# Graph attention layers without POOL and with combined weights; bias, ring slots and dispatch of the last layers moved

## The edit

- In the attention layers the products of the feature weights with the attention vectors are made first, on TensorE (`al_x`, `ar_x`), so that the rows and the destination terms come from the normalised input itself; the transposed features are no longer made.
- `far` now holds -1e30 or the logarithm of the edge count, and the exponential yields the weight times the count; POOL takes no part any more. ScalarE adds the destination term while it copies a group out of PSUM; VectorE does the leaky step, the addition of `far` and the maximum. Of the three turned heads of a group ScalarE copies two and VectorE one.
- The attention weights are put in place before the products of the layer ahead have ended; the end of the layer is done by halves of the features, with half of the next statistics between them.
- The bias of the third graph layer opens its PSUM groups.
- The eight units of the last layer use six slots in the order 5, 0, 1, 2, 4, 3, 5, 0, not 5, 0, 1, 2, 5, 0, 1, 2.
- The tokens of the last layer are gathered ahead of the branch between sparse and dense, with a one-hot over all 512 places that is made from one number per token.

```diff
 
 
+LAST_SLOTS = (RING + 1, 0, 1, 2, RING, RING - 1, RING + 1, 0)
+
...
         return (RING + at, turn) if at < SPARE else (at - SPARE, EARLY_TURNS + turn)
-    turn, at = divmod(u - U_E3, RING)
-    return (RING + 1, WIDE_TURNS + turn) if at == 0 else (at - 1, EARLY_TURNS + WIDE_TURNS + turn)
+    at, again = LAST_SLOTS[u - U_E3], LAST_SLOTS[:u - U_E3].count(LAST_SLOTS[u - U_E3])
+    return at, (EARLY_TURNS if at < RING else 0) + WIDE_TURNS + again
 
 
...
+
+
+        def copied(n, h):
+            g, q = divmod(n * HEADS + h, HG)
+            return (sem("wT_a"), 2 * g + q + 1) if q < 2 else (sem("wT_v"), g + 1)
 
...
+                if slot == OVW:
+                    sp.wait_ge(sem("out_taken"), 1)
                 sp.dma_start(slot_tile(slot), weights[u]).then_inc(sem(f"slot{slot}_full"), 16)
             sp.wait_ge(sem("result"), 1)
...
 
-            def gat(n):
-                for gi in range(HEADS // HG):
-                    g.wait_ge(sem("att_exp"), n * (HEADS // HG) + gi + 1)
-                    g.tensor_tensor(att(gi), att(gi), cN[:, :, :].unsqueeze(1).to_broadcast([P, HG, NH, N]),
-                                    ALU.mult).then_inc(sem("att_ready"), 1)
-
-            gat(0)
...
+            def product_N(w, act, begun=False):
                 for h in range(NH):
                     for j in range(2):
                         o = ps[:, 4 + 2 * h + j, 0:HD]
                         for k in range(KD):
                             last = mm(o, act[:, k, h * P:(h + 1) * P], w[:, k * D + j * HD:k * D + (j + 1) * HD],
-                                      start=k == 0, stop=k == KD - 1 and bias is None)
-                        if bias is not None:
-                            last = mm(o, ones[0:1, :], bias[:, j * HD:(j + 1) * HD], start=False, stop=True)
+                                      start=k == 0 and not begun, stop=k == KD - 1, skip_group_check=begun)
                 return last
+
+            def bias_N(bias):
+                for h in range(NH):
+                    for j in range(2):
+                        mm(ps[:, 4 + 2 * h + j, 0:HD], ones[0:1, :], bias[:, j * HD:(j + 1) * HD],
+                           start=True, stop=False, skip_group_check=True)
 
             def layernorm_T(n):
...
             def gat(n, lnidx):
+                pe.wait_ge(sem("gat_w"), n + 1)
+                nc.tensor.transpose(ps[:, 3, 0:P], bd[:, 0, :], ident[:, :]).then_inc(sem("bd_turn"), 1)
+                pe.wait_ge(sem("bdT_ready"), n + 1)
+                mm(ps[:, 3, P:P + 4 * KD], bdT, alr, start=True, stop=True).then_inc(sem("alr_done"), 1)
                 layernorm_T(lnidx)
                 normalised(lnidx)
-                pe.wait_ge(sem("gat_w"), n + 1)
-                for k in range(KD):
-                    last = mm(feat(0)[:, k, :], bd[:, 0, :], xT[:, k, :], start=True, stop=True)
-                last.then_inc(sem("ftT_done"), 1)
+                pe.wait_ge(sem("alr_ready"), n + 1)
+                for h in range(NH):
+                    for k in range(KD):
+                        last = mm(ps[:, 3, h * HEADS + 2 * k:h * HEADS + 2 * k + 2], xT[:, k, h * P:(h + 1) * P],
+                                  ar_x[:, k, :], start=True, stop=True)
+                last.then_inc(sem("a2_done"), 1)
 
                 def natural(i, s):
...
 
                 def rows(gi):
-
+                    if gi:
+                        pe.wait_ge(sem("arow_taken"), n * (HEADS // HG) + gi)
                     for q in range(HG):
                         h = gi * HG + q
                         last = mm(ps[:, q // 2, (q % 2) * N:(q % 2 + 1) * N],
-                                  al[:, h // 2, h % 2:h % 2 + 1].to_broadcast([P, P]), hT[:, h // 2, :],
+                                  al_x[:, h // 2, h % 2:h % 2 + 1].to_broadcast([P, P]), xT[:, h // 2, :],
                                   start=True, stop=True)
                     last.then_inc(sem("arow_done"), 1)
 
+                rows(0)
                 natural(0, "ft")
-                pe.wait_ge(sem("ftT_ready"), n + 1)
-                for h in range(NH):
-                    for k in range(KD):
-                        last = mm(ps[:, 3, h * HEADS + 2 * k:h * HEADS + 2 * k + 2], hT[:, k, h * P:(h + 1) * P],
-                                  ar[:, k, :], start=True, stop=True)
-                last.then_inc(sem("a2_done"), 1)
-                rows(0)
+                rows(1)
                 pe.wait_ge(sem("ft_ready"), n + 1)
                 natural(1, "res")
+                rows(2)
                 pe.wait_ge(sem("a2_ready"), n + 1)
...
-                    M = n * HEADS + h
                     if h >= 2:
-                        pe.wait_ge(sem("wT_ready"), M - 1)
...
 
-                for gi in range(1, HEADS // HG):
-                    pe.wait_ge(sem("arow_taken"), n * (HEADS // HG) + gi)
-                    rows(gi)
                 for gi in range(HEADS // HG):
                     G = n * (HEADS // HG) + gi
-                    pe.wait_ge(sem("att_ready"), G + 1)
+                    if gi == 1:
+                        rows(3)
+                    pe.wait_ge(sem("att_exp"), G + 1)
                     h = gi * HG
                     turn(h)
...
 
+            pe.wait_ge(sem("out_taken"), 1)
+            bias_N(rw1[:, 0:D])
             pe.wait_ge(sem("ln_xn"), NH * 7)
             for k in range(KD):
...
             arrived(U_L3G)
-            last = product_N(unit(U_L3G), hT, rw1[:, 0:D])
+            last = product_N(unit(U_L3G), hT, True)
             used(U_L3G, last)
...
             positions()
+
+            pe.wait_ge(sem("onehot3_ready"), 1)
+            for k in range(KD):
+                if k >= 2:
+                    pe.wait_ge(sem("xsel_odd" if k % 2 else "xsel_even"), KD // 2 + k // 2)
+                for h in range(NH):
+                    last = mm(ps[:, k % 2, :], xn[:, h, k * P:(k + 1) * P], p3f[:, h, :],
+                              start=h == 0, stop=h == NH - 1)
+                last.then_inc(sem("xsel_done"), 1)
+            pe.wait_ge(sem("xsel_even"), KD)
+            pe.wait_ge(sem("xsel_odd"), KD)
 
             def sparse3():
...
             take_turned(0)
+            act.wait_ge(sem("counts_ready"), 3)
+            A(cN[:, :, :], cN[:, :, :], ACT.Ln).then_inc(sem("log_ready"), 1)
 
             for r in range(2):
...
             def gat(n, lnidx):
+                act.wait_ge(sem("bd_turn"), n + 1)
+                A(bdT, ps[:, 3, 0:P], ACT.Copy).then_inc(sem("bdT_ready"), 1)
+                act.wait_ge(sem("alr_done"), n + 1)
+                A(alr_x, ps[:, 3, P:P + 4 * KD], ACT.Copy).then_inc(sem("alr_ready"), 1)
                 layernorm(lnidx)
-                act.wait_ge(sem("ftT_done"), n + 1)
-                A(hT[:, :, :], feat(0), ACT.Copy).then_inc(sem("ftT_ready"), 1)
+                NG = HEADS // HG
+
+                def destinations(gi):
+                    act.wait_ge(sem("arow_done"), n * NG + gi + 1)
+                    rows = ps[:, 0:2, :].rearrange("p a (b n) -> p (a b) n", b=2)
+                    for q in range(HG):
+                        for dh in range(NH):
+                            h = gi * HG + q
+                            last = A(att(gi)[:, q, dh, :], rows[:, q, :], ACT.Identity, bias=a2[:, dh, h:h + 1])
+                    last.then_inc(sem("arow_taken"), 1)
+
+                def exponential(gi):
+                    act.wait_ge(sem("hmax_ready"), n * NG + gi + 1)
+                    for q in range(HG):
+                        for dh in range(NH):
+                            last = A(att(gi)[:, q, dh, :], att(gi)[:, q, dh, :], ACT.Exp,
...
+                                     bias=hm[:, gi % 2, 1, q, dh:dh + 1])
+                    last.then_inc(sem("att_exp"), 1)
+
+                def copy_turned(gi):
+                    for h in range(gi * HG, gi * HG + 2):
+                        act.wait_ge(sem("wT_done"), n * HEADS + h + 1)
+                        if h >= 2:
+                            act.wait_ge(sem("head_done"), n * HEADS + h - 1)
+                        A(att_T(h).rearrange("p a b -> p (a b)"), ps[:, 2 + h % 2, :], ACT.Copy
+                          ).then_inc(sem("wT_a"), 1)
+
+                act.wait_ge(sem("a2_ready"), n + 1)
+                destinations(0)
                 act.wait_ge(sem("ft_done"), n + 1)
-                act.wait_ge(sem("gat_w"), n + 1)
                 for h in range(NH):
                     last = A(ft1[:, h, :, 0:HE].rearrange("p (a b) e -> p a b e", a=2),
                              nat(h).rearrange("p a (b e) -> p a b e", e=HE), ACT.Copy)
                 last.then_inc(sem("ft_ready"), 1)
-
-                def exponential(gi):
...
-                NG = HEADS // HG
+                destinations(1)
                 act.wait_ge(sem("res_done"), n + 1)
                 A(view(qflat, 0, 2 * NH, HD), ps[:, 4:8, 0:HD], ACT.Copy).then_inc(sem("res_ready"), 1)
```

(159 more changed lines are left out.)

28 lines of the change are left out of this document (7 added, 21 removed).

## The computation

```python
def _layernorm(x, axis=-1, eps=1e-05):
    m = jnp.mean(x, axis=axis, keepdims=True)
    v = jnp.var(x, axis=axis, keepdims=True)
    return (x - m) / jnp.sqrt(v + eps)
...
        src, dst = (edge_index[0], edge_index[1])
        h = jax.nn.relu(_rgcn(x, W_rel1, W_root1, b1, src, dst, edge_type))
        h = _gate(h, query_embs, Wg, bg, Wq, bq)
        h = jax.nn.relu(_rgcn(h, W_rel2, W_root2, b2, src, dst, edge_type))
        h = _gate(h, query_embs, Wg, bg, Wq, bq)
...
        # _L1_gnn_ref; _L2_gnn_ref computes the same with its own weights
        hh = h.reshape(n, H, D)
        ft = jnp.einsum('nhd,ed->nhe', hh, W_fc)
        a1 = jnp.einsum('nhd,hd->nh', ft, attn_l)
        a2 = jnp.einsum('nhd,hd->nh', ft, attn_r)
        e = jax.nn.leaky_relu(a1[src] + a2[dst], negative_slope=NEG_SLOPE)
        m = jax.ops.segment_max(e, dst, num_segments=n)
        ee = jnp.exp(e - m[dst])
        denom = jax.ops.segment_sum(ee, dst, num_segments=n)
        alpha = ee / denom[dst]
        agg = jax.ops.segment_sum(alpha[:, :, None] * ft[src], dst, num_segments=n)
        res = jnp.einsum('nhd,ed->nhe', hh, W_res)
        return jax.nn.relu((res + agg).reshape(n, H * D))
...
        # _L3_gnn_ref
        norm = deg_inv_sqrt[src] * deg_inv_sqrt[dst]
        h = x @ W
        msg = h[src] * norm[:, None]
        out = jax.ops.segment_sum(msg, dst, num_segments=n)
        return out + b
...
        # _L3_ffn_ref, top 1 of 8 experts
        h = jax.nn.relu(x @ Wi_e) @ Wo_e
        return (acc + w_e[:, None] * h, None)
...
    x = x + _L0_gnn_ref(_layernorm(x), ...)      # relational graph layer with gates
    x = x + _L0_ffn_ref(_layernorm(x)[None], L0_ffn_weight)[0]
    x = x + _L1_gnn_ref(_layernorm(x), ..., src, dst)   # attention, 12 heads of 64
    x = x + _L1_ffn_ref(_layernorm(x)[None], ...)[0]    # 16 experts and a shared one
    x = x + _L2_gnn_ref(_layernorm(x), src, dst, ...)   # attention, 12 heads of 64
    x = x + _L2_ffn_ref(_layernorm(x)[None], ...)[0]    # top 2 of 8 experts
    x = x + _L3_gnn_ref(_layernorm(x), edge_index, L3_gnn_W, L3_gnn_b)
    x = x + _L3_ffn_ref(_layernorm(x)[None], ...)[0]
```

## The kernel as it stood

| what | value |
|---|---|
| median of 3 runs | 2578.51 us (2575.18 to 2581.4) |
| the profiled execution | 2569.63 us, its span 2568.0 us |
| mean granted TensorE clock of the span | 0.884 of full speed |
| first attention layer, 678.60 to 754.90 us of the span | PE busy 44.79 us, DVE 47.59, ACT 25.19, POOL 13.73; DMA share 0.07; clock 0.77 |
| second attention layer, 1886.60 to 1965.40 us | PE busy 44.77 us, DVE 48.47, ACT 25.19, POOL 13.72; DMA share 0.00; clock 0.72 |
| 16 experts, 814.00 to 1880.00 us | PE busy 695.80 us; DMA share 1.00, 423 GB/s |
| last two layers, 2431.00 to 2568.00 us | PE busy 99.23 us; DMA share 0.28; clock 0.84 |

### Profiler output for the unedited kernel

How to read it: one execution, slowest core, us unless ns; L and a number is a source line. 1 busy time by engine, 2 the same in 40 slices (tenths; PEclk the granted TensorE clock), 3 DMA queues, 4 the chain that set the end, 5 groups by cost and what they waited for, 6 DMA issues and landing times.

```text
span 2568.0 us, 33388 instructions
## 1 busy us (share of the span) xinstructions
PE 1979.2 (77%) x14586; PEld 1067.9 (42%) x14586; DVE 544.1 (21%) x930; ACT 510.1 (20%) x932; POOL 289.1 (11%) x381
## 2 busy tenths in 40 slices
PE   9999999999668656657767766565657779899777
PEld 5753377335455222223333422222236437365343
DVE  6037710674364000000000000000043300000111
ACT  0059710893230000000000000000022111111100
POOL 1227700672020000000000000000001000000000
PEclk9999999999779777788888887788777799999979
DMA  5520022000504999999999999999920699897903
GB/s 191 135 111 1 1 111 111 1 1 1 221 1 157 429 429 429 429 430 428 429 427 429 427 430 427 413 428 427 427 111 1 253 428 375 346 415 307 391 29 160
DMA packets 80343, 686.66 MB, mean 267 GB/s; under 512 B 42953, under 2 KB 42953, under 8 KB 43346
## 3 DMA queue, kind: packets, MB, share of 16 engines
q1 hardware_dynamic: 80210, 684.67, 64.4%
HBM read 683.86 MB, written 0.79 MB: 267 GB/s over the span
## 4 chain that ended last, share of the span: by engine, by line
PE 47%; DMA 33%; ACT 9%; DVE 7%; issue 2%; SPq 1%; POOL 0%; DVEq 0%; ACTq 0%; POOLq 0%
DMA ring<-in_weights 18%; DMA late<-in_weights 15%; PE ps L627 8%; ACT ps L1477 5%; PE ps L996 4%; PE ps L1007 3%; PE ps L1199 3%; PE ps L762 3%; PE ps L1175 3%; PE ps L935 3%; PE ps L1159 2%; PE ps L1216 2%; ACT late L1452 2%; PE ps L776 1%; PE ps L639 1%
## 5 line engine op out<-in xcount | busy, mean ns | idle before, releaser
L996 PE MATMUL ps<-ring,scratch 128*32 128x256 f32 x3120 | 240.9, 456 | 162.4 <-DMA ring<-in_weights 162.4
L1783 DVE TENSOR_TENSOR scratch<-ps,qTs 128x1024 f32<-128x1024 f32 x192 | 231.1, 1222 | 203.2 <-ACT ps L1477 201.2
L996 PEld LDWEIGHTS ps<-ring,scratch 128*32 128x32 f32 x3120 | 105.8, 126 | 292.8 <-DMA ring<-in_weights 207.3
L1906 DVE TENSOR_TENSOR scratch<-scratch,ps 128x128 f32<-128x128 f32 x96 | 27.7, 288 | 916.0 <-ACT scratch L1560 916.0
L1477 ACT ACTIVATE ps<-ps,bgr 128x1024 f32<-128x1024 f32 x192 | 204.9, 1084 | 30.3 <-PE ps L762 28.8
L762 PE MATMUL ps<-late 64*128 64x512 f32 x768 | 199.4, 624 | 10.9 <-DVE scratch L1783 9.8
L996 PE MATMUL ps<-late,scratch 128*32 128x256 f32 x1488 | 121.2, 476 | 77.1 <-DMA late<-in_weights 66.5
L1560 ACT ACTIVATE scratch<-ps 128x128 f32<-128x128 f32 x96 | 26.6, 278 | 756.7 <-PE ps L996 756.7
L537 POOL TENSOR_TENSOR scratch<-scratch 128x512 f32<-128x512 f32 x96 | 121.8, 1269 | 301.1 <-DVE scratch L1783 294.9
L1007 PE MATMUL ps<-ring,scratch 128*32 128x384 f32 x1040 | 135.4, 623 | 23.9 <-ACT scratch L1562 23.9
L517 POOL TENSOR_TENSOR late<-late,mask 32x256 f32<-32x256 f32 x192 | 113.6, 607 | 61.8 <-ACT late L1426 53.8
(11 more groups left out here) (327 smaller groups left out, 2459.0 us busy)
## 6 DMA issues: line engine op xcount, KB each, us to landing
ring<-in_weights SPq DMA_DIRECT2D x198, 2304.0 KB, 21.1
late<-in_weights SPq DMA_DIRECT2D x90, 2304.0 KB, 20.5
qTs<-in_qT SPq DMA_DIRECT2D x32, 96.0 KB, 3.1
x<-in_x SPq DMA_DIRECT2D x1, 768.0 KB, 4.6
out<-x SPq DMA_DIRECT2D x1, 768.0 KB, 3.3
sm<-in_small SPq DMA_DIRECT2D x1, 347.0 KB, 5.2
bgr<-in_small SPq DMA_DIRECT2D x16, 0.8 KB
scratch<-in_edges SPq DMA_DIRECT2D x1, 51.0 KB, 2.0
```

Source lines behind the costliest of these rows:

```text
L996: last = mm(ps[32 * j:32 * j + 32, 0, 0:2 * P], xe[par][:, 3 * part + kk, :], unit(u)[:, b:b + 2 * P], start=part == 0 and kk == 0, stop=p ...
L1783: tt(prod(c)[:, bs, :, :], ps[:, b:b + 2, :].rearrange("p a (i n) -> p a i n", n=NB), q_re[:, c % 4, c // 4, :].rearrange("p (b i) -> p b ...
```

## Expected

Serial attention layers, paced by VectorE, and the expert weight stream, unable to restart until they end, were taken as the bound. Savings of 39 + 3.4 + 8 = 50 us gave 2528 us, range 2518 to 2542.

## Measured

New time over old: 0.9921, so faster.

| what | before | after |
|---|---|---|
| median of 15 runs each | 2575.86 us (2565.77 to 2586.64) | 2560.92 us (2545.55 to 2567.53) |
| ratio to before, 95% interval | | 0.9921 [0.9905, 0.9937] |
| the profiled execution, its span | 2569.63 us, 2568.0 us | 2549.09 us, 2547.5 us |

By the ratio the kernel is 0.8% faster; the two medians lie 14.9 us apart, 0.6%. This is where the spans differ. A stage ends where the next one starts: at VectorE's residual ahead of a layer's statistics, or at the first transposes of the next input.

The account below looks back on a forecast made before the run.

Parts of the forecast that it names:

- 39 us in the attention layers: Both serial attention layers: 19 us saved in the first, 20 us in the second, reaching the end of the run in full.
- 3.4 us from the bias: Third graph layer: four bias products of 0.84 us move into a wait for VectorE, saving 3.4 us.
- 8 us from the ring slots: Last experts: six slots remove 7 us of the 13.83 us wait for weights and a 1.5 us slow start.
- the pace of the loop over the groups: Attention layers: a group falls from about 8.2 us to 6.2 us on VectorE or ScalarE, about 8 us saved.
- POOL's last multiply off the end: End of the attention loop: the group 3 multiply on POOL and the copies behind it leave, about 3 us saved.
- Combined weights: Attention layer, before the first row: the transposed feature product and its copy go, about 5.5 us saved.
- weights in place early: Attention layer: the weight copies are made early, saving 1.4 us.
- The finish by halves: End of an attention layer: finishing half by half saves 1 to 2 us.
- the forecast's way to no gain: Expert stream, 1,066 us at 423 GB/s, runs 5% slower: 2580 us; chances within 0.2% 0.02, slower 0.01.
- The dispatch ahead of the branch: Last layer: dispatch starts about 2.8 us earlier, but TensorE's branch, now behind it, costs about 3 us: zero.

## Afterwards

### Why the prediction was right in direction and wrong in size

The forecast was 50 us less, 2528 us, from 39 us in the attention layers, 3.4 us from the bias, 8 us from the ring slots. The median came to 2560.92 us, and the kernel got 0.8% faster (ratio 0.9921 [0.9905, 0.9937]). The spans of the two profiled executions differ by 20.5 us, and the terms of the forecast add up to 50.4 us, so by the spans 29.9 us are missing: 23.8 us in the attention layers, 2.2 us at the bias, 1.0 us at the slots and 2.9 us in stages that were forecast at zero. By the medians another 5.6 us are missing. Where they lie stays open, as only this one, faster execution of the kernel after has a trace.

**The main cause: TensorE's clock in the attention layers.** The step that failed is the pace of the loop over the groups. The forecast gave a group of heads 6.2 us, "on either engine", meaning VectorE and ScalarE, and counted no time of TensorE. From the first exponential to the finish the four groups of the first layer took 31.6 us, 7.9 us each. With POOL gone and VectorE relieved, TensorE entered the chain, and it ran most of its part at the lower clock level, 1.2 GHz. The layers fell from 78.2 and 80.7 us to 70.1 and 73.7 us, 15.2 us in place of 39. When matmuls that nobody reads filled TensorE's idle stretches and nothing else was changed, both layers took 64.1 us and the ratio to the kernel before went to 0.9832 [0.9807, 0.9857]. So the clock accounts for 15.6 of the missing 23.8 us. The other 8.3 us lie nearly all ahead of the first exponential and are told below. The same filling in the kernel before brought its layers to 77.1 and 74.4 us only (ratio 0.995 [0.9933, 0.9967]). With both kernels filled, at granted clocks of 0.91 to 0.95, the change is worth 23.3 us in the two layers. Windows of the first layer of the kernel before (start and end, length, busy time of PE, PEld, DVE, ACT and POOL, granted clock, DMA share, GB/s), at and behind the transposes of the input:

```profile
682.50:687.50 5.00, 2.82 (x12) 2.42 (x12) 2.12 (x4) 1.14 (x2) 0.00 (x0) 0.61 0.26 111
687.50:692.50 5.00, 4.98 (x33) 4.67 (x34) 0.00 (x0) 1.45 (x1) 0.00 (x0) 1.00 0.00 0
```

The same place in the kernel after, and a stretch in the loop over the groups:

```profile
682.50:687.50 5.00, 4.22 (x20) 4.22 (x21) 0.40 (x1) 0.73 (x1) 0.00 (x0) 0.50 0.00 0
687.50:692.50 5.00, 5.00 (x21) 4.46 (x22) 0.18 (x1) 1.07 (x3) 0.00 (x0) 0.57 0.00 0
...
707.50:715.00 7.50, 7.50 (x32) 7.14 (x32) 5.11 (x4) 2.27 (x6) 0.00 (x0) 0.50 0.00 0
```

In the loop stretch TensorE is busy for all of 7.50 us at half of full speed, and ScalarE behind it had been idle for 6.0 us when the rows of the last group came. At the same place of a filled layer two heads were collected in 2.05 us, not 3.51.

**The layer by parts.** Each part was forecast; the third column of times is the kernel after with TensorE's idle stretches filled. The loop ends where VectorE takes up the finish.

| part of the first layer | before | after | after, filled | forecast of the gain |
|---|---|---|---|---|
| up to the first exponential | 28.6 us | 27.8 us | 25.7 us | 6.9 us |
| loop over the groups | 39.1 us | 31.6 us | 27.7 us | 11 us |
| finish and statistics | 10.6 us | 10.7 us | 10.7 us | 1 to 2 us |

- *VectorE at 6.2 us a group, and POOL's last multiply off the end: 11 us.* About right at the higher clock level: the loop lost 11.4 us when filled, with 1.2 us of that from the finish, and 7.5 us as it stands. The leaky step is 1.76 us throughout, where it took 3.6 to 4.8 us beside POOL. The Trainium skill, page SBUF — State Buffer, section "SBUF: two separate sides", says that a VectorE operation with two SBUF inputs and a GpSimd operation that reads SBUF exclude each other for the whole instruction; the trace agrees, with 1.76 us alone and 4.09 us beside a POOL multiply of 3.42 us.
- *Combined weights, 5.5 us, and weights in place early, 1.4 us.* The second step that failed is that these would show in full at the first exponential. It came 0.7 us earlier in the first layer and 0.6 us later in the second, and with TensorE filled 2.9 and 2.6 us earlier. Undoing the combined weights alone moved it 4.6 and 3.8 us later, so most of that gain is real, but it was given back. In the first layer the rows of the first group were complete 3.2 us earlier, not 6.9: TensorE's 24 narrow products, no longer behind a wide one, took 5.28 us in place of 2.58, and the rows 2.77 us in place of 1.63. From the rows to the negated maximum it took 8.0 us in place of 6.6, as ScalarE's additions stand ahead of VectorE's passes. Then the exponential waited 2.5 us for ScalarE, in place of 1.4; a table load of 1.28 us is in both. The program now has ScalarE add the terms of two groups ahead of the first exponential, beside the feature copies, and the second of these copies needs a product of TensorE that ended at 698.9 us.
- *The finish by halves, 1 to 2 us.* About as forecast. TensorE waits 9.45 us from the last collected head to the next transposes, where it waited 10.60 us; in the second layer it is 8.03 us against 10.60. VectorE takes up the first half behind its last copy of a turned head, while the last heads are still being collected. In the table this gain stands in the row of the loop.

From the chain and the timeline before:

```profile
693.06 2.58 PE ps L865 x24
695.63 1.63 PE ps L856 x6
...
703.70 0.17 DVE L1838 TENSOR_SCALAR hm<-hm 128x6 f32<-128x6 f32 x1
...
705.25 2.50 ACT L1520 ACTIVATE scratch<-scratch,hm 128x256 f32<-128x256 f32 x6
...
754.90 2.82 PE L649 MATMUL ps<-ident,xn 128*128 128x128 f32 x12 [10.60 <-DVE xn L1697]
```

From the timeline after:

```profile
699.13 0.17 DVE L1878 TENSOR_SCALAR hm<-hm 128x6 f32<-128x6 f32 x1
...
701.77 2.49 ACT L1545 ACTIVATE scratch<-scratch,hm 128x256 f32<-128x256 f32 x6
...
744.01 2.82 PE L663 MATMUL ps<-ident,xn 128*128 128x128 f32 x12 [9.45 <-DVE xn L1735]
```

**Behind the layers.** TensorE leaves the first one at the lower level, and the score products take 5.3 us where they took 2.9. The ranking and the expert stage grew by 2.8 us. The stream of expert weights itself did not change, 1070 us at 422 GB/s before and after, so that the forecast's way to no gain did not come true.

**The bias moved to the front, 3.4 us.** The third graph layer gained 1.2 us. The forecast put the bias into TensorE's wait for VectorE's statistics, but TensorE comes out of its own branch only 5.2 us behind the residual, when the statistics are nearly done, and then makes the eight bias matmuls at the lower level in 5.48 us where they took 3.36 us. The layer's first product starts 10.7 us behind the residual, not 7.1. In one run with the bias last again, and the dispatch inside the branch again, the layer took 35.95 us against 35.51: the move is worth 0.4 us.

**The dispatch ahead of the branch, forecast zero.** The forecast had the dispatch start 2.8 us earlier and the branch behind it cost 3 us. It did start 2.7 us earlier, but the branch was undersized: TensorE was idle for 5.34 us between dispatch and first expert product, where it had been idle for 0.83 us. So the stage grew by 1.4 us. That product then took 5.7 us, not 4.1, behind the idle time. Before, TensorE was idle for 4.85 us at the branch too, but most of that passed while VectorE built the one-hot. With the dispatch inside the branch and the bias last again, the last 127.0 us became 124.0 us: the dispatch move costs 3.4 us, the bias gives back 0.4 us. The Trainium skill, page Runtime: NRT & Kernel Launch, section "Instruction fetch mechanics", says that a taken branch to a target outside the fetched pages stalls for a fetch; the 4.8 to 5.3 us for which TensorE is idle at its branches fit that, but no run here took the branch alone away.

**Six ring slots, 8 us.** Right in mechanism and near in size: the 13.83 us wait for weights is gone. The last experts gained 7.0 us in the kernel after, where the moved branch took 1.6 us back, and 8.6 us with the bias and the dispatch put back.

Two points stay open. ScalarE's copies put ahead of its additions gave 70.5 us in both layers, 0.5 us more and 3.2 us less than after, within what layers with the same code show (70.1 to 73.7 us); at the higher clock level this was not tried. And with half of the collecting products left out, the layers fell by 1.5 and 4.9 us only, less than a chain through TensorE had been expected to give.

### What to carry to other kernels

When a change relieves the engine that sets the pace, cost the next one in the chain at the clock it will really have: read the granted clock by windows of the layer, and give every engine of the chain a term, even one that was idle before. Here short matmuls between waits ran mostly at the lower level. Filling TensorE's waits with matmuls nobody reads is a cheap probe of what the clock costs, and here it was worth as much as the change itself (0.9832 against 0.9921). Before a stage is moved ahead of a branch, look at what the branch hides under now: here it came out from under VectorE's work, and the move cost 3.4 us.

### What the runs showed of the hardware

- The granted clock of a layer with identical code was 0.73 in one place and 0.61 in another, and the layer 70.1 and 73.7 us long; with TensorE's idle stretches filled, both were at 0.95 and at 64.12 us to the hundredth.
- Taking half of the collecting products off TensorE did not raise its clock reliably: the layers' granted clock went from 0.73 and 0.61 to 0.67 and 0.65. With 104 more matmuls it was 0.95 in both.
- One-row bias matmuls of 384 columns are not cheaper than those with 128 rows: 0.42 us each (0.84 us for a pair) against 0.34 us each (4.07 us for twelve) at the higher level. Eight in a row took 5.48 us at the lower.
- TensorE was idle for 4.75 to 5.34 us at its branches in the last two layers, with no engine named as the one it waited for.
